# Delta-rule attention with a ternary FFN: diagonal and off-diagonal 64x64 tiles alternate, keys stay on chip, half of the FFN moves to the ramp

**Profile.** How to read it: one execution, slowest core, us unless ns; L and a number is a source line. 1 busy time by engine, 2 the same in 40 slices (tenths; PEclk the granted TensorE clock), 3 DMA queues, 4 the chain that set the end, 5 groups by cost and what they waited for, 6 DMA issues and landing times.

```text
span 401.0 us, 14566 instructions; the slowest of 8 cores (391.3 to 401.0 us)
## 1 busy us (share of the span) xinstructions
PE 342.3 (85%) x6290; PEld 248.8 (62%) x6290; DVE 233.7 (58%) x488; ACT 132.4 (33%) x270; POOL 164.5 (41%) x315
## 2 busy tenths in 40 slices
PE   0566574488896999999999999999999889999985
PEld 0343253265575778778877886866776446575575
DVE  4423829559588759866975976885564221333153
ACT  1235436454353335325423732630321101011100
POOL 9305308859753654581754567257100160000000
PEclk9975559579998999999999999999999969999999
DMA  7100212415423522434461253355217611100000
GB/s 194 42 23 0 39 42 68 105 33 126 107 51 97 157 58 42 123 82 94 108 146 33 38 137 70 66 148 118 55 18 168 186 23 32 55 2 3 2 15 15
DMA packets 47407, 29.23 MB, mean 73 GB/s; under 512 B 36464, under 2 KB 43248, under 8 KB 47344
## 3 DMA queue, kind: packets, MB, share of 16 engines
q1 hardware_dynamic: 46752, 28.00, 29.3%
q10 hardware_dynamic: 592, 0.30, 0.3%
HBM read 13.94 MB, written 8.06 MB: 55 GB/s over the span
## 4 chain that ended last, share of the span: by engine, by line
PE 70%; DVE 11%; issue 6%; DMA 6%; ACT 3%; SPq 2%; POOL 0%; DVEq 0%; ACTq 0%; POOLq 0%
PE bank L560 10%; PE bank L569 5%; PE bank L438 4%; PE bank L450 4%; PE bank L584 3%; PE bank L650 3%; PE bank L526 3%; DMA kend_in<-k_dram 3%; DMA KtD<-Kt 3%; PE bank L685 2%; PE bank L597 2%; PE bank L749 2%; PE bank L610 2%; PE bank L672 2%; PE bank L623 2%
## 5 line engine op out<-in xcount | busy, mean ns | idle before, releaser
L1283 POOL TENSOR_TENSOR lane_t<-lane_n,lane_x 128x15 f32<-128x15 f32 (+7 forms) x120 | 38.6, 322 | 58.2 <-DMA lane_n<-n_dram 49.3
L560 PE MATMUL bank<-kq,KtD 128*64 128x64 f32 (+1 forms) x1024 | 47.8, 247 | 10.6 <-DMA KtD<-Kt 8.3
L560 PEld LDWEIGHTS bank<-kq,KtD 128*64 128x64 f32 x1024 | 41.4, 145 | 17.5 <-issue 15.5
L1286 POOL TENSOR_TENSOR lane_x<-lane_x,lane_t 128x15 f32<-128x15 f32 (+7 forms) x120 | 38.0, 317 | 9.4
L1240 POOL TENSOR_TENSOR dk<-cum 128x512 f32<-128x512 f32 x8 | 9.6, 1196 | 69.5 <-DVE cum L969 69.5
L569 PE MATMUL bank<-cst 128*32 128x256 f32 (+2 forms) x96 | 29.7, 391 | 1.6 <-DVE Xc L1049 0.9
L1028 DVE COPY_PREDICATED AS<-cst,bank 128x384 f32<-128x384 int32 x32 | 18.5, 584 | 16.0 <-PE bank L560 16.0
L1448 ACT ACTIVATE kend<-Kt,ek 128x64 f32<-128x64 f32 x96 | 23.7, 334 | 0.0
L1256 POOL TENSOR_TENSOR KQF<-efull,kn 128x768 f32<-128x768 f32 x8 | 19.6, 2450 | 5.7 <-ACT efull L1422 5.7
L969 DVE TENSOR_TENSOR_SCAN cum<-rst,dk 128x512 f32<-128x512 f32 x16 | 19.4, 1212 | 2.4 <-ACT dk L1397 2.4
L1113 DVE TENSOR_TENSOR yS<-bank,betas 128x128 f32<-128x128 f32 x32 | 9.1, 284 | 19.7 <-PE bank L650 19.7
(11 more groups left out here) (162 smaller groups left out, 811.3 us busy)
## 6 DMA issues: line engine op xcount, KB each, us to landing
KtD<-Kt SPq DMA_DIRECT2D x16, 384.0 KB, 5.1
k_dram<-kend SPq DMA_DIRECT2D x8, 384.0 KB, 2.4
kend_in<-k_dram SPq DMA_DIRECT2D x32, 96.0 KB, 2.6
wt<-in_win SPq DMA_DIRECT2D x4, 640.0 KB, 7.3
XF<-x_dram SPq DMA_DIRECT2D x32, 64.0 KB, 2.4
lane_n<-n_dram SPq DMA_DIRECT2D x16, 124.0 KB, 3.0
x_dram<-lane_x SPq DMA_DIRECT2D x16, 124.0 KB, 2.4
n_dram<-AS SPq DMA_DIRECT2D x32, 32.0 KB, 2.2
```

The source lines that it names most:

```text
L560: ins = pe.matmul(v3(dst[hd[h], o:o + kinds * C], kinds)[:, :, i * SUB:(i + 1) * SUB], KtD[h][:, m * 96 + i * SUB:m * 96 + i * SUB + C], r ...
L1283: pool.tensor_tensor(tv, lane_n[:, m * SUB + m + 1:m * SUB + BASE].unsqueeze(2).to_broadcast([L, rows, m + 1]), xv[:, m, 0:m + 1].unsqueez ...
L1286: pool.tensor_tensor(xv[:, m + 1:, 0:m + 1], xv[:, m + 1:, 0:m + 1], tv, ALU.subtract).then_inc(s["lane_step"], 1)
```

**Starting point.**

| | us |
|---|---|
| median of 3 runs | 403.83 (401.07 to 405.55) |
| span of the profiled execution, slowest core | 401.0 (cores 391.3 to 401.0) |
| TensorE busy (PE) | 342.3 (85%) |
| TensorE weight loads (PEld) | 248.8 (62%) |
| VectorE busy (DVE) | 233.7 (58%) |
| GpSimd busy (POOL) | 164.5 (41%) |
| ScalarE busy (ACT) | 132.4 (33%) |

**Computes.**

```python
# x: (16, 256, 128); H = 16 heads of DH = 64; all float32
x = layernorm(x)                     # outer norm; it is also the residual
xn = layernorm(x) * ln_w + ln_b
q, k, v = (xn @ W.T for W in (Wq, Wk, Wv))           # split in heads
alpha, aR = sigmoid(xn @ Wa.T + ba), sigmoid(xn @ WaR.T + baR)
beta, gamma = sigmoid(xn @ Wb.T + bb), sigmoid(xn @ Wg.T + bg)
def step(S, R):                      # for each of 256 tokens
    kn = k_t / max(norm(k_t), 1e-12)
    r = clip(v_t - S.T @ kn, -1, 1)
    S = alpha_t * S
    S = S + beta_t * outer(kn, v_t - kn @ S)
    R = aR_t * R
    R = R + gamma_t * outer(kn, r - kn @ R)
    o = S.T @ q_t + R.T @ q_t
attn = o @ Wo.T + x
ffn: h = silu(x@w1*s1) * (x@w2*s2); h = gelu(h@h1*s); h = gelu(h@h2*s); y = h@w3*s
return x0 + attn + ffn
```

**Change tried.**

- On the host, the features of q, k and both gates are swapped between the two heads of a pair. A head's features then lie on the 64 partitions opposite to its tokens: matmuls that contract over features use the off-diagonal 64x64 tiles of the array, those that contract over tokens the diagonal ones.
- The products read K^ in place, over 64 rows, from a ring of two tiles; the zero-padded copies and their DMAs are gone. Matmuls of the products (off-diagonal) alternate with those of the first inversion level (diagonal) of an earlier quad; in the pass over chunks, output matmuls are put between others in the same manner.
- The decayed keys are no longer sent through DRAM: TensorE multiplies K^ with diagonal matrices of the decays, which GpSimd makes, and ScalarE copies the result from PSUM.
- Matmuls on constants are gone. The first two FFN layers run in the ramp, silu is built from exp and ln on ScalarE and one more VectorE step, and the last two layers run later. The two layer norms use bn_stats and bn_aggr.
- AS and AR get four buffers in place of three, kendT three in place of two. Bodies are replaced by one written-out order for each engine.

```diff
+NPR = 4
+NKT = 3
...
-KEEP_UNITS, KEEP_TIMES = 3, (2, 1, 1)
-
-KEEP_L0NX, KEEP_L0ZD, KEEP_L1NX, KEEP_L1ZD = (128, 256), (0, 128), (256, 256), (512, 0)
...
-        Kt = sb("Kt", NM * 96)
-        KtD = ring("KtD", 2, NM * 96)
-        kend = sb("kend", 4 * (T - C))
+        Kt = ring("Kt", 2, NM * 96)
+        ends = sb("ends", 12 * C)
+        kendT = ring("kendT", NKT, 12 * C)
...
-            def keys_out(n):
-
-                need(sp, "kend", n + 1)
-                need(sp, "k_in", (n - 1) * 4 * 16)
-                sp.dma_start(k_dram[n % 2].rearrange("e d t -> (e d) t"), kend[:, :]).then_inc(s["k_out"], 16)
-
-            def keys_in(n):
-
-                need(sp, "k_out", (n + 1) * 16)
-                need(sp, "kT", n)
-                for h in range(2):
-                    for j in range(2):
-                        e = 2 * h + j
-                        sp.dma_start(v3(kend_in[e * SUB:(e + 1) * SUB, :], 2),
-                                     k_dram[n % 2, 2 * h:2 * h + 2, :, j * 2 * (T - C):(j + 1) * 2 * (T - C)].rearrange("i d t -> d i t")).then_inc(s["k_in"], 16)
-
-            def keys_spread(n):
-
-                need(sp, "kdiag", n + 1)
-                need(sp, "kfar", n + 1)
-                need(sp, "pr_ps", OPS * n)
-                if n == 0:
-                    sp.wait_ge(s["ready"], 1)
-                for h in range(2):
-                    sp.dma_start(KtD[h][hd[h], :], Kt[hd[h], :]).then_inc(s["k_spread"], 16)
...
+            load_x(); load_weights(0); load_up(); load_weights(1); load_wo(0); load_h1(); load_s3(); clear_x(); load_weights(2); blocks_out(0, 0)
+            blocks_out(0, 1); lanes_in(0); blocks_out(1, 0); lanes_out(0); blocks_out(1, 1); inverses_in(0); lanes_in(1); blocks_out(2, 0); blocks_out(2, 1)
...
-            def keep_warm(i):
-
-
-                if i == 0:
-                    need(pe, "vt_sb", NQ)
-                    need(pe, "kn", NQ)
-                for _ in range(KEEP_TIMES[i]):
-                    pe.matmul(PA0[0:SUB, :], ident[:, 0:SUB], cst[:, :], start=True, stop=True)
...
                     pe.wait_ge(s["ld_up"], 16 * 2)
-                    need(pe, "vt_sb", NQ)
-                    need(pe, "kn", NQ)
-                need(pe, "h1_sb", o)
-                pe.matmul(PA0[:, :], w1[:, o * P:(o + 1) * P], xnT[:, :], start=True, stop=True)
-                pe.matmul(PA1[:, :], w2[:, o * P:(o + 1) * P], xnT[:, :], start=True, stop=True).then_inc(s["up_ps"], 1)
+                    pe.wait_ge(s["xnT_sb"], 1)
+                need(pe, "h1_sb", o - 1)
+                up, gate = ((SB, RB), (OB, IV))[o % 2]
+                pe.matmul(up[:, :], w1[:, o * P:(o + 1) * P], xnT[:, :], start=True, stop=True)
...
-            def products(n, g):
-
-                y, chunks = (0, (g,)) if g < NCH else (1, (2 * (g - NCH), 2 * (g - NCH) + 1))
-                kinds, kq_first = (3, 0) if y == 0 else (2, 3)
-                dst = (PR0, PR1)[g % 2]
-                need(pe, "kp", n + 1)
-                need(pe, "qq", n + 1)
-                need(pe, "k_spread", (n + 1) * 2 * 16)
-                need(pe, "pr_sb", OPS * n + g - 1)
-                for ci, c in enumerate(chunks):
-                    for p in range(2):
-                        m = (y * 2 + p) * NCH + c
-                        o = (ci * 2 + p) * kinds * C
-                        for i in range(2):
-                            rhs = v3(kq[:, :], 5)[:, kq_first:kq_first + kinds, p * T + c * C + i * SUB:p * T + c * C + (i + 1) * SUB]
-                            for h in range(2):
-                                ins = pe.matmul(v3(dst[hd[h], o:o + kinds * C], kinds)[:, :, i * SUB:(i + 1) * SUB],
-                                                KtD[h][:, m * 96 + i * SUB:m * 96 + i * SUB + C], rhs, start=True, stop=True)
-                ins.then_inc(s["pr_ps"], 1)
...
+            def products_s(n, c, m=None):
+
+                need(pe, "kp", n + 1)
+                need(pe, "qq", n + 1)
+                need(pe, "kdiag", n + 1)
+                need(pe, "kfar", n + 1)
+                free_products(n, c)
+                dst = (PR0, PR1)[c % 2]
+                for j in range(4):
+                    p, i = j // 2, j % 2
+                    rhs = v3(kq[:, :], 5)[:, 0:3, p * T + c * C + i * SUB:p * T + c * C + (i + 1) * SUB]
                     for h in range(2):
...
+                        f = hd[1 - h]
+                        o = (p * NCH + c) * 96 + i * SUB
+                        ins = pe.matmul(v3(dst[hd[h], p * 3 * C:(p + 1) * 3 * C], 3)[:, :, i * SUB:(i + 1) * SUB], Kt[n % 2][f, o:o + C], rhs[f], start=True, stop=True)
+                    if j == 3:
+                        ins.then_inc(s["pr_ps"], 1)
+                    if m is not None:
+                        nx0_pair(m, 4 * c + j)
+
+            def products_r(n, u, m=None):
+
+                free_products(n, NCH + u)
+                dst = (PR0, PR1)[u]
+                for j in range(8):
+                    c, p, i = 2 * u + j // 4, j // 2 % 2, j % 2
+                    rhs = v3(kq[:, :], 5)[:, 3:5, p * T + c * C + i * SUB:p * T + c * C + (i + 1) * SUB]
+                    for h in range(2):
+                        f = hd[1 - h]
+                        o = ((2 + p) * NCH + c) * 96 + i * SUB
+                        w = (j // 4 * 2 + p) * 2 * C
+                        ins = pe.matmul(v3(dst[hd[h], w:w + 2 * C], 2)[:, :, i * SUB:(i + 1) * SUB], Kt[n % 2][f, o:o + C], rhs[f], start=True, stop=True)
+                    if j == 7:
+                        ins.then_inc(s["pr_ps"], 1)
+                    if m is not None:
+                        zd0_pair(m, 8 * u + j)
+
+            def turn_keys(n, u):
+
+                need(pe, "ends", n + 1)
+                free_products(n, OPS + u)
+                dst = (PR0, PR1)[u]
+                for j in range(6):
+                    p, c = j // 3, j % 3
+                    m = 2 * u + p
+                    for h in range(2):
+                        f = hd[1 - h]
+                        o = (m * NCH + c) * 96 + SUB
+                        ins = pe.matmul(dst[hd[h], j * C:(j + 1) * C], Kt[n % 2][f, o:o + C], ends[f, (m * 3 + c) * C:(m * 3 + c + 1) * C], start=True, stop=True)
+                ins.then_inc(s["kT_ps"], 1)
...
+            def nx0_pair(n, j):
+
+                if j == 0:
                     need(pe, "x_in", (n + 1) * 4 * 16)
                     need(pe, "n_sb", 2 * n + 2)
                     need(pe, "z1", n)
                     need(pe, "acc_add", n - 1)
-                keep_clock(half, KEEP_L0NX[half])
-                for m, y, c, p in matrices(half):
-                    for h in range(2):
-                        ins = pe.matmul(v3(IV[hd[h], m * SUB:(m + 1) * SUB], 2), prod(n, y, c, p, 0)[hd[h], :],
-                                        v4(XF[hd[h], m * C:(m + 1) * C], 2, 2)[:, :, 0], start=True, stop=True)
-                if half:
+                    if n == 0:
+                        pe.wait_ge(s["g1_sb"], HT)
+                y, c, p = j // 8, j // 2 % NCH, j % 2
+                for h in range(2):
+                    ins = pe.matmul(v3(IV[hd[h], j * SUB:(j + 1) * SUB], 2), prod(n, y, c, p, 0)[hd[h], :],
+                                    v4(XF[hd[h], j * C:(j + 1) * C], 2, 2)[:, :, 0], start=True, stop=True)
+                if j == NM - 1:
                     ins.then_inc(s["nx0"], 1)
 
-            def level0_zd(n, half):
-
-                if half == 0:
...
+            def zd0_pair(n, j):
+
+                if j == 0:
                     need(pe, "p0_sb", n + 1)
                     need(pe, "zt", n + 1)
-                keep_clock(half, KEEP_L0ZD[half])
-                for m, y, c, p in matrices(half):
+                for h in range(2):
+                    ins = pe.matmul(v3(IV[h * DH:h * DH + P0W, j * SUB:(j + 1) * SUB], 2), Xc[hd[h], j * P0W:(j + 1) * P0W],
+                                    v4(Zf[n % 2][hd[h], j * C:(j + 1) * C], 2, 2)[:, :, 1], start=True, stop=True)
+                if j == NM - 1:
+                    ins.then_inc(s["zd0"], 1)
...
                     for h in range(2):
-                        ins = pe.matmul(pc(SB, p)[hd[h], :], kqf(n, KF_S, p, c)[hd[h], :], pc(Sst[c % 2], p)[hd[h], :], start=True, stop=True)
+                        f = hd[1 - h]
+                        pe.matmul(SB[hd[h], 3 * P + p * DH:3 * P + (p + 1) * DH], kqf(n, KP_S, p, c)[f, :], pc(Sst[c % 2], p)[f, :],
+                                  start=(p == 0), stop=False, skip_group_check=True)
+                for p in range(2):
+                    for h in range(2):
+                        f = hd[1 - h]
+                        ins = pe.matmul(pc(SB, p)[hd[h], :], kqf(n, KF_S, p, c)[f, :], pc(Sst[c % 2], p)[f, :], start=False, stop=True, skip_group_check=True)
                 ins.then_inc(s["sw_ps"], 1)
...
+            def s_out_own(n, c, p):
+
+                for h in range(2):
```

(130 more changed lines are left out.)

863 lines of the change are left out of this document (303 added, 560 removed).

**Forecast.** The prediction took TensorE to bound the kernel from 140 to 290 us, with VectorE's 22 to 23 us a body as the next limit. Sum: 404 - 25 - 24 + 13 - 15 - 5 = 348 us, range 326 to 374.

**After the run.** Change in run time: -6.3%.

The changed kernel takes 378.1 us (376.3 to 382.1), the kernel before 404.1 us: ratio 0.937, 95% interval 0.929 to 0.945, so 26 us faster. The forecast was 348 us with a range of 326 to 374; the direction was right, the size less than half of it. Now and then a run is some per cent longer at a lower clock of some cores; where such runs move a median, that of the shorter ones is given too.

The account below looks back on a forecast made before the run.

Parts of the forecast that it names:

- The term for the FFN: First two FFN layers go from the full late stages into a ramp where TensorE has idle time: 24 us saved.
- the spreading DMA in the ramp: In the ramp, the DMA on the chain, 5.1 us for the first quad, goes; part of the 5 us saved there.
- what leaves TensorE's queue in the middle leaves the time: From 140 to 290 us, work leaving TensorE's queue shortens the time until VectorE's 22 to 23 us a body limits.
- 24 to 25 us a quad: Length forecast for a body after all terms, just above VectorE's work.
- its rival: Without constant matmuls the granted clock falls to 0.50 for a fifth of the span: about 412 us; slower by over 1%, 0.04.
- The limit assumed: From 140 to 290 us, VectorE's 22 to 23 us a body becomes the next limit after TensorE.
- The constant matmuls (25 us): Matmuls on constants, 29.7 us on TensorE, leave; they fill some waits, so 25 us saved.
- Alternation (15 us): Products and L584 overlap with neighbours on other tiles of the array: 15 us back over the kernel.
- The turned keys (13 us): Turning the decayed keys on TensorE, 24 matmuls a quad, 384 records at 35 ns: 13 us more.
- the ramp (5 us): In the ramp the spreading DMA goes and norms shorten, but silu is added and TensorE is at half clock: 5 saved.

**Why the prediction was right about the direction and twice too large.**

**The main cause of the 26 us is where the FFN stands.** With the whole FFN left out, the kernel before takes 375.1 us and the changed one 369.3 us (by the shorter runs 370.7 and 368.6). So the FFN costs 28 to 33 us in the kernel before and 9 us in the changed one, and 20 to 24 of the 25 us between the two kernels are the FFN's place. The runs without FFN scatter by 8 to 11 us, so this share is known to some 6 us; 4.0 us of matmuls on constants left the kernel before together with its FFN. The stages show where it counts. The drain of the slowest core went from 106.8 to 77.6 us once the FFN's first half ran in the ramp and its third layer in the middle. Leaving the FFN out shortens the drain of the kernel before to 75.1 us and does nothing to that of the changed one (77.2). The new places aren't free: without FFN the changed kernel's ramp ends 4 us earlier and its middle is 5 us shorter.

**The term for the FFN (24 us, taken as the busy time of its first two layers) came out near for another reason.** Narrowing just those matmuls in the kernel before took 11 us from their own busy time on the slowest core and gave 2 us: the drain's clock fell from 1.00 to 0.88 on the same core, and the rest ran longer. What the move gained is the FFN's whole presence in the drain, not the columns of two layers. That the number is near is luck.

**A second limit of that drain wasn't looked at.** From 299.6 to 319.3 us the chain that ended last in the kernel before runs through the DMA queue: the queue issues 2.3 MB of FFN weights, and then the read-back of the decayed keys takes 10.5 us where its median is 2.6.

```profile
302.10 1.31 SPq L275
...
303.46 0.50 SPq L276
...
308.81 10.46 DMA kend_in<-k_dram
...
320.19 0.43 DVE Rst L1105 x2
```

The changed kernel has neither in its drain: it loads the FFN's weights at 4 and at 236 us, and keeps the keys on the chip. The prediction counted only the spreading DMA in the ramp. TensorE was busy 21.5 of the 24.4 us from 297.5 to 321.9, so with the FFN in place this wait alone is worth little. The kernel without FFN still loads the weights, so the 28 to 33 us leave out what the load costs, and that wasn't measured alone.

**The step that failed is "what leaves TensorE's queue in the middle leaves the time".** The forecast said 24 to 25 us a quad; the changed kernel takes 36.2 us a quad in the middle, with the third FFN layer in it, and 35.0 us without any FFN. There, TensorE's busy time over four quads is 109.0 us against 132.4 us in the kernel before without FFN, and the stage takes 139.8 us against 135.9. None of the 23 us that left TensorE's busy time left the stage; they turned into waits, and the clock fell from 0.97 to 0.85. The prediction's sum had no term for waits or for a lower clock in the middle; they stood only in its rival.

**A misread row fed that step.** VectorE's 23.2 us busy was read from a window of 30 us and taken for the work of a body, and the bodies were said to be about 30 us long. The outputs are added 34.0 us apart (192.47 less 158.48), so VectorE has 24.7 us a quad before (98.6 over 4) and 26.3 us after. The limit assumed was 22 to 23.

```profile
158.48 0.41 DVE L1126 TENSOR_TENSOR acc<-acc,bank 128x256 f32<-128x256 f32 x1
...
192.47 0.41 DVE L1126 TENSOR_TENSOR acc<-acc,bank 128x256 f32<-128x256 f32 x1
```

The 24 to 25 us a body don't follow from the prediction's own terms either. Constants, turned keys and alternation (25, 13 and 15 us over eight quads) take 3.4 us from a body: that makes 27 us from 30, and 31 us from the real 34.

**VectorE did not stay as it was.** Its products for K^ took 712 ns each before and 1408 ns after, since the new order starts them beside GpSimd's large ones. In the kernel before the pair took 1.28 us, with GpSimd idle from 199.7 to 204.1 us:

```profile
203.44 1.28 DVE L996 TENSOR_TENSOR Kt<-ek,kn 128x512 f32<-128x512 f32 x2
```

VectorE and then GpSimd in the changed kernel:

```profile
182.17 3.70 DVE L884 TENSOR_TENSOR Kt<-ek,kn 128x512 f32<-128x512 f32 x2
```

```profile
181.83 1.26 POOL L1120 TENSOR_TENSOR Kt<-ek,kn 128x512 f32<-128x512 f32 x1
183.05 2.27 POOL L1108 TENSOR_TENSOR KQF<-efull,kn 128x768 f32<-128x768 f32 x1
```

Two that take 0.7 us each alone last 3.7 us beside GpSimd's. The Trainium skill's page "SBUF — State Buffer", section "Who interferes with whom", says that a VectorE tensor_tensor with both inputs in SBUF contends with GpSimd's reads. The trace agrees: 1.85 us each beside GpSimd against 0.7. Narrowing VectorE's operand products for six quads took 22 us from its busy time and 9 us from the kernel, but only 4 of the 9 in the middle, where 14 us of VectorE's work had gone (the ramp gave another 4). So VectorE holds a small part of the middle. The chain that ended last says the same: in the middle of the kernel before it lies on TensorE for 99% of the time, in that of the changed kernel for 68%, on VectorE for 18%, and for 12% it is time in which the engine waited for nothing that the profile shows. How much of the rest is hand-overs in the fixed orders, the clock, or GpSimd's longer list (86.7 us against 71.6) was not taken apart.

**One standstill in the middle is seen on every core.** Some 3 us after the changed kernel issues the load of the third and last layers' weights (235.9 us on the slowest core), TensorE stops, for 5.4 us there and for 3.5 to 5.9 us over the eight cores. On the slowest core VectorE and ScalarE stop with it, while the DMA engines are 87% busy:

```profile
239.00:244.40 5.40, 0.00 (x0) 0.00 (x0) 0.00 (x0) 0.00 (x0) 2.73 (x9) 0.72 0.87 290
```

```profile
244.42 0.37 PE L490 MATMUL bank<-Zf,Xc 64*48 64x32 f32 x3 [5.42 <-issue]
```

The trace shows nothing that TensorE waited for. No run moved this load, so whether it causes the standstill stays open.

**The constant matmuls (25 us) were over-sized.** Left out of the kernel before, they gave 11 us (403.4 to 392.7): the middle of its slowest core went from 135.7 to 131.1 us while the clock there fell from 1.00 to 0.92. Of its cores the two that kept 0.99 took 126.5 and 127.8 us, the one at 0.89 took 134.5: what is gained there, 9 us or 1, goes with the clock. Put back in the changed kernel they cost 16 us (378.1 to 394.3). So the rival named in the prediction, a clock that falls when they go, was real, but it took back a part and did not turn the sign.

**Alternation (15 us) was right in mechanism and near in size.** With the features' swap alone undone the kernel takes 389.3 us, 11 more: its middle is 14.5 us longer and its drain 8.4 us shorter, at a clock of 0.96 where the changed kernel's has 0.65. A step with four records of a product and four of the inversion takes 0.16 us on four distinct tiles and 0.28 us on two, at a clock of 1.00 both times. The Trainium skill's page "TensorEngine Tiling (Array Packing)", section "Key Properties", says that different tiles can load weights and multiply in parallel; the trace agrees by these two numbers. In the middle, TensorE's busy time is 124.0 us with the swap and 141.5 us without; how much of that is the pass over chunks was not taken apart.

**The turned keys (13 us) and the ramp (5 us).** The keys occupy 16.2 us beside others; what they cost in time was not measured alone. The ramp ended 6.6 us earlier (first output at 151.9 against 158.5 us), with the FFN's first half in it.

**Why the parts don't add up.** Constants gave 11 to 16 us and the swap 11 when changed alone, but with the FFN out, all that is not FFN is worth 2 to 6 us together. A reading that fits, though no run shows it by itself: each takes work from TensorE, and once one has made it wait, the next gives little. The lower clock is part of it: the changed kernel's drain runs at 0.65 on the slowest core, and with the swap undone, which gives TensorE more work in the middle, the drain has 0.96 and is 8 us shorter. The new orders and GpSimd's collisions may also have cost something; that wasn't isolated.

**What to carry to other kernels.**

Take the length of a repeated body from two equal events, not from the window of a query, and compare each engine's work with that. When an engine is at 99% and the next at 73%, the second is the limit for the sum of all removals, and waits, half clock and collisions make the real limit higher still (here 35 us a quad where the busiest engine had 27). Work moved out of a full drain into idle stages pays most: here it cost 28 to 33 us where it stood and 9 us in its new places. To price such a move, leave the work out of both kernels: cutting only its columns showed 2 us, as it left the rest of the matmuls in place and lowered the clock. Look at the clock of every stage before a small difference is called nothing.

**What was not expected of the hardware.**

- Cores with the same instructions differ by their clock: a drain of 64.6 us at 0.89 and 75.4 us at 0.65.
- Constant matmuls in a serial stage bring the clock back (0.95) and still cost 22 us, when three of them stand ahead of each group.
- Narrowing that took 11 us from its own matmuls moved TensorE's busy time in that drain by 3 us and the kernel by 2 us, as the clock fell from 1.00 to 0.88.
- Without the constant matmuls the same four quads took from 126.5 us at a clock of 0.99 to 134.5 us at 0.89 on the cores of one execution.
